# Linear attention: key products from rounded parts and rests, and a second right side rounded on VectorE

**Trace summary.** The page is one execution under the profiler, slowest core; times in us unless marked ns, Lnnn a source line. Parts: engine busy times, 40 slices in busy tenths (PEclk is TensorE's granted clock), DMA queues, the critical chain, the costliest instruction groups (busy, mean ns, idle before and its releaser), DMA issues. The chain is left out here.

```text
span 770.5 us, 15760 instructions; the slowest of 8 cores (763.4 to 770.5 us)
## 1 busy us (share of the span) xinstructions
PE 665.1 (86%) x6081; PEld 567.9 (74%) x6081; DVE 537.8 (70%) x958; ACT 440.4 (57%) x994; POOL 388.4 (50%) x395
## 2 busy tenths in 40 slices
PE   5995955567989999999999999999999988749995
PEld 4663844356779888798888887888878877648885
DVE  2684457376887988888878888898788843355554
ACT  1443526253776776767767677686677735324441
POOL 2341603153466666656667666667675544235440
PEclk9998976577999999999999999999999969958998
DMA  8700000513032240341513404314133000830000
GB/s 249 239 1 1 1 0 11 105 42 83 7 91 38 61 97 8 91 59 40 97 25 75 97 2 97 57 42 97 20 80 70 15 14 15 130 48 1 0 1 28
DMA packets 23353, 43.09 MB, mean 56 GB/s; under 512 B 4848, under 2 KB 11120, under 8 KB 22512
## 3 DMA queue, kind: packets, MB, share of 16 engines
q1 hardware_dynamic: 23280, 42.09, 24.6%
HBM read 41.46 MB, written 0.62 MB: 55 GB/s over the span
## 5 line engine op out<-in xcount | busy, mean ns | idle before, releaser
L1360 DVE SCALAR_TENSOR_TENSOR conv_out<-delta_banks,taps_head,conv_out 128x510 f32<-128x510 f32 (+2 forms) x192 | 139.8, 741 | 5.5 <-ACT conv_out L1165 3.0
L1418 DVE TENSOR_TENSOR y<-delta_banks,c_level 128x512 f16<-128x512 f32 x112 | 77.7, 694 | 51.3 <-PE delta_banks L1648 51.0
L1382 DVE TENSOR_TENSOR delta_matrices<-delta_banks,decay 128x768 f32<-128x768 f32 x64 | 58.1, 948 | 20.6 <-PE delta_banks L1597 20.6
L1165 ACT ACTIVATE conv_out<-delta_banks,taps_head 128x512 f32<-128x512 f32 x64 | 43.8, 686 | 43.6 <-PE delta_banks L1547 42.6
L1077 POOL TENSOR_TENSOR y_cols_low<-XT,y_cols_high 128x1024 fp32r<-128x1024 f32 x14 | 33.1, 2363 | 55.8 <-ACT y_cols_high L1191 55.8
L1266 ACT ACTIVATE x<-delta_banks 128x512 f16<-128x512 f32 x80 | 47.3, 591 | 21.0 <-PE delta_banks L1666 20.9
L1547 PE MATMUL delta_banks<-XT_high,w_kqv_high 128*128 128x512 f32 x128 | 56.2, 439 | 1.7 <-POOL w_kqv_low L1037 1.7
L1665 PE MATMUL delta_banks<-y,t 128*128 128x64 f16 x640 | 50.3, 196 | 7.7 <-DVE y L1418 7.6
L1665 PEld LDWEIGHTS delta_banks<-y,t 128*128 128x128 f16 x640 | 42.1, 99 | 19.4 <-DVE y L1418 11.0
L1271 ACT ACTIVATE t<-delta_banks 128x512 f16<-128x512 f32 x80 | 48.2, 602 | 11.9 <-PE delta_banks L1666 11.9
L1547 PE MATMUL delta_banks<-XT_high,w_kqv_low 128*128 128x512 f32 x128 | 51.7, 404 | 0.0
(11 more groups left out here) (225 smaller groups left out, 2142.6 us busy)
## 6 DMA issues: line engine op xcount, KB each, us to landing
decays_spread<-decay_scratch SPq DMA_DIRECT2D x16, 768.0 KB, 9.1
w_kqv_head<-in_w_in SPq DMA_DIRECT2D x16, 512.0 KB, 10.3
w_z_head<-in_w_in SPq DMA_DIRECT2D x16, 256.0 KB, 8.2
w_out_head<-in_w_out SPq DMA_DIRECT2D x16, 256.0 KB, 9.4
up_words<-in_pg SPq DMA_DIRECT2D x1, 1024.0 KB, 10.1
up_words<-in_pu SPq DMA_DIRECT2D x1, 1024.0 KB, 13.1
up_words<-in_pd SPq DMA_DIRECT2D x1, 1024.0 KB, 15.1
delta_matrices<-in_sg SPq DMA_DIRECT2D x8, 128.0 KB, 5.8
```

The lines of the kernel that those rows point to most:

```text
L1165: a.activation(cv[:, ct, :], bank[:, PB[ct], :], ACT.Copy, scale=cw[:, m % 2, ct, 3:4]).then_inc(s["conv_scaled"], 1)
L1360: v.scalar_tensor_tensor(acc[:, :, lag:256], raw[:, :, 0:256 - lag], cw[:, m % 2, ct, 3 - lag:4 - lag], acc[:, :, lag:256], ALU.mult, ALU. ...
L1382: v.tensor_tensor(MP2[:, m % 3, 2 * b:2 * b + 2, part, :], bank[:, PB[K + part], 0:384].unsqueeze(1).to_broadcast([P, 2, 384]), D[:, 2 * b ...
L1418: v.tensor_tensor(Y16[:, lv, :, :].rearrange("p g (b two s) -> p g b two s", two=2, s=1 << lv)[:, :, :, 0, :], bank[:, YB, :].rearrange("p ...
```

**Starting point.**

| what | value |
|---|---|
| time, median of 3 runs (lowest to highest) | 771.28 us (769.77 to 771.43) |
| the profiled execution: its own time / span of its slowest core | 772.68 us / 770.5 us |
| spans of the eight cores | 763.4 to 770.5 us |
| busy: TensorE matmul / weight load / VectorE / ScalarE / GpSimd | 665.1 / 567.9 / 537.8 / 440.4 / 388.4 us |
| the same from 211 to 616 us (405 us) | 386.3 / 339.2 / 337.3 / 291.4 / 260.8 us |

**Reference program.**

```python
q = l2norm(silu(conv(x @ Wq))) / sqrt(128); k = l2norm(silu(conv(x @ Wk))); v = silu(conv(x @ Wv))
for t in range(256):                      # per sequence and value head
    state = state * exp(g_t)
    delta = (v_t - state @ k_t) * beta_t
    state = state + outer(delta, k_t)
    o_t   = state @ q_t
y = norm_w * rms_normed(o) * silu(x @ Wz);  out = y @ Wout
```

**Change tried.** Keys and queries are each split into a rounded part (`KQH`, fp32r) and the rest (`KQL`, fp32r), which lie side by side. ScalarE makes the rounded parts, VectorE the rest of the keys, GpSimd the rest of the queries. The key products are then three passes, high by high, high by low and low by high, accumulated in PSUM, and one matmul has the key and the query columns together. The order of the blocks in the results, decays and seeds is turned about to fit. `round_v` goes from ScalarE to VectorE, right behind the sum. The first half of TensorE's gate is cut in two, and one part goes ahead of `turn_sums`. The core of the diff (the new names of semaphores and the exchanged block numbers are left out):

```diff
...
         kn = sb("k_unit", [P, 512])
+        KQH, KQL = sb("kq_high", [P, 2, 2, 256], F32R), sb("kq_low", [P, 2, 2, 256], F32R)
         aspread = sb("decays_spread", [P, 4, 384])
...
                 ks = slice(2 * b, 2 * b + 2)
-                g.tensor_tensor(D[:, ks, 256:384], aspread[:, ks, 256:384], D[:, ks, P - 1:P].to_broadcast([P, 2, P]), ALU.mult).then_inc(s["off_done"], 1)
+                g.tensor_tensor(D[:, ks, 256:384], aspread[:, ks, 256:384], D[:, ks, 255:256].to_broadcast([P, 2, P]), ALU.mult).then_inc(s["off_done"], 1)
+
+            def q_low(m):
+
+                pool.wait_ge(s["q_high"], m + 1)
+                g.tensor_tensor(KQL[:, :, 1, :], cv[:, Q, :].rearrange("p (b t) -> p b t", b=2), KQH[:, :, 1, :], ALU.subtract).then_inc(s["q_low"], 1)
             def keep_left(n):
...
                 rnorm(0)
+                q_low(0)
                 for b in range(2):
...
                 later(kqv_low)
+                ahead(q_low)
                 output(wo_low)
...
                              bias=c["eps10"][:, 0:1]).then_inc(s["qadd_done"], 1)
+            def q_high(m):
+
+                if m:
+                    act.wait_ge(s["kk_done"], m * 2)
+                a.activation(KQH[:, :, 1, :], cv[:, Q, :].rearrange("p (b t) -> p b t", b=2), ACT.Copy).then_inc(s["q_high"], 1)
+
+            def k_high(m):
+                act.wait_ge(s["k_unit"], m + 1)
+                a.activation(KQH[:, :, 0, :], kn[:, :].rearrange("p (b t) -> p b t", b=2), ACT.Copy).then_inc(s["k_high"], 1)
+
             def keep_v(m, half):
...
                 a.activation(W0[:, :], bank[:, WB, :], ACT.Copy).then_inc(s[name + "_kept"], 1)
-
-            def round_v(h):
-                act.wait_ge(s["v2_kept"], h + 1)
-                a.activation(VR1[:, :], VT2[:, h % 2, 1, :], ACT.Copy).then_inc(s["v2_rounded"], 1)
             def keep_whole(n, lv):
...
                 silu(0, V1)
+                q_high(0)
+                k_high(0)
                 for half in range(2):
...
                 ahead(scale_out, V1)
-                solving(round_v)
                 now(keep_x, 2)
...
                 ahead(silu, V0)
+                ahead(q_high)
                 now(keep_x, 3)
...
                 now(z_high)
+                ahead(k_high)
                 now(keep_t, 4)
...
                 gate(last, 1)
-                round_v(last)
                 y_high(before)
...
                 v.tensor_tensor(kn[:, :], bank[:, PB[K], :], cv[:, K, :], ALU.mult).then_inc(s["k_unit"], 1)
+            def k_low(m):
+                dve.wait_ge(s["k_high"], m + 1)
+                v.tensor_tensor(KQL[:, :, 0, :], kn[:, :].rearrange("p (b t) -> p b t", b=2), KQH[:, :, 0, :], ALU.subtract).then_inc(s["k_low"], 1)
+
             def matrices(m, b):
...
                         dve.wait_ge(s["o_done"], (m - 2) * 2)
+                parts = bank[:, PB[K]:PB[K] + 2, :].rearrange("p g n -> p (g n)").rearrange("p (s r t) -> p s r t", r=2, t=P)
                 for part in range(2):
-                    v.tensor_tensor(MP2[:, m % 3, 2 * b:2 * b + 2, part, :], bank[:, PB[K + part], 0:384].unsqueeze(1).to_broadcast([P, 2, 384]),
-                                    D[:, 2 * b:2 * b + 2, :], ALU.mult).then_inc(s["mp_done"], 1)
+                    v.tensor_tensor(MP2[:, m % 3, 2 * b:2 * b + 2, part, :].rearrange("p k (s t) -> p k s t", s=3), parts[:, 1:4, part, :].unsqueeze(1).to_broadcast([P, 2, 3, P]),
+                                    D[:, 2 * b:2 * b + 2, :].rearrange("p k (s t) -> p k s t", s=3), ALU.mult).then_inc(s["mp_done"], 1)
             def gain_input(h):
...
                 v.tensor_tensor(rows, bank[:, WB, :], rows, ALU.add).then_inc(s["v2_kept"], 1)
+                dve.wait_ge(s["v2_kept"], h + 1)
+                v.tensor_copy(VR1[:, :], rows).then_inc(s["v2_rounded"], 1)
             def front():
...
                 unit_k(0)
+                k_low(0)
                 matrices(0, 0)
...
                 ahead(scan, 2)
+                ahead(k_low)
                 output(gated, 0)
...
                 if b == 0:
-                    pe.wait_ge(s["k_unit"], m + 1)
-                    pe.wait_ge(s["silu_done"], m * 4 + Q + 1)
+                    pe.wait_ge(s["k_low"], m + 1)
+                    pe.wait_ge(s["q_low"], m + 1)
                 else:
                     pe.wait_ge(s["mp_done"], m * 4 + 2)
-                o = b * 256
-                for r, rhs in ((0, kn[:, :]), (1, cv[:, Q, :])):
-                    parts = bank[:, PB[K + r], 0:384].rearrange("p (s t) -> p s t", s=3)
-                    t.matmul(parts[:, 0:3:2, :], kn[:, o:o + P], rhs[:, o:o + 256].rearrange("p (s t) -> p s t", s=2), start=True, stop=True)
-                    last = t.matmul(parts[:, 1, :], kn[:, o + P:o + 256], rhs[:, o + P:o + 256], start=True, stop=True)
+                first_rows = bank[:, PB[K] + 1, :].rearrange("p (s r t) -> p r s t", s=2, r=2)
+                last_rows = bank[:, PB[K], 256:512]
+                for n, (rows, cols) in enumerate(((KQH, KQH), (KQH, KQL), (KQL, KQH))):
+                    t.matmul(first_rows, rows[:, b, 0, 0:P], cols[:, b, :, :].rearrange("p r (s t) -> p r s t", s=2), start=n == 0, stop=n == 2)
+                for n, (rows, cols) in enumerate(((KQH, KQH), (KQH, KQL), (KQL, KQH))):
+                    last = t.matmul(last_rows, rows[:, b, 0, P:256], cols[:, b, :, P:256], start=n == 0, stop=n == 2)
                 last.then_inc(s["kk_done"], 1)
...
                 last.then_inc(s["out_done"], 1)
+            def gate_part(h, j, kk):
+
+                if kk == 0:
+                    if j == 0:
+                        pe.wait_ge(s["z_low"], h + 1)
+                    if h + 2 < N:
+                        pe.wait_ge(s["conv_done"], (h + 2) * 4 + V0 + j + 1)
+                    else:
+                        pe.wait_ge(s["v_kept"], N * 2)
+                        pe.wait_ge(s["added"], max(h - 1, 0) * 2)
+                for k, (a, b) in enumerate(((wzH, XH), (wzH, XL), (wzL, XH))):
+                    ins = t.matmul(bank[:, 6 + j, :], a[:, kk, j * P:j * P + P], b[:, kk, :], start=kk == 0 and k == 0, stop=kk == 1 and k == 2)
+                if kk:
+                    ins.then_inc(s["z_done"], 1)
+
             def gate(h, j):
-
-                if j == 0:
-                    pe.wait_ge(s["z_low"], h + 1)
-                if h + 2 < N:
-                    pe.wait_ge(s["conv_done"], (h + 2) * 4 + V0 + j + 1)
-                else:
-                    pe.wait_ge(s["v_kept"], N * 2)
-                    pe.wait_ge(s["added"], max(h - 1, 0) * 2)
                 for kk in range(2):
-                    for k, (a, b) in enumerate(((wzH, XH), (wzH, XL), (wzL, XH))):
-                        ins = t.matmul(bank[:, 6 + j, :], a[:, kk, j * P:j * P + P], b[:, kk, :], start=kk == 0 and k == 0, stop=kk == 1 and k == 2)
-                ins.then_inc(s["z_done"], 1)
+                    gate_part(h, j, kk)
             def level_left(n, lv):
...
                 now(level_left, 3)
+                solving(gate_part, 0, 0)
                 ahead(turn_sums)
-                solving(gate, 0)
+                solving(gate_part, 0, 1)
                 now(level_right, 3)
...
```

More of the change, by code:

```diff
@@ L791, in sync_store @@
         for tt in range(self.NT):
-            sp.dma_start(self.scratch[tt // 2, :, tt % 2, :], self.rows[tt * 32:tt * 32 + 32, 0, :]).then_inc(self.s_scratch, 16)
+            sp.dma_start(self.scratch[tt // 2, :, 1 - tt % 2, :], self.rows[tt * 32:tt * 32 + 32, 0, :]).then_inc(self.s_scratch, 16)
         for tt in range(1, self.NT, 2):
@@ L937, in linear_attention @@
         names = ("kqv_loaded taps_loaded0 taps_loaded1 z_loaded out_loaded out_high out_low y_high y_low kqv_high kqv_low z_high z_low cols proj conv_scaled conv_step conv_done silu_done "
-                 "pair ones spread scanned off_done left_kept sq_done ss_done ss_kept ss_turned norm_done qadd_done rnorm rk_cast k_unit v_turned v_kept kk_done mp_done m16_done "
+                 "pair ones spread scanned off_done left_kept sq_done ss_done ss_kept ss_turned norm_done qadd_done rnorm rk_cast k_unit q_high q_low k_high k_low v_turned v_kept kk_done mp_done m16_done "
                  "seeded minus_i z_done zs_done y_ready y_masked t_first xt_ready x_kept t_kept w0a w0a_kept r1 r1_kept c1 "
@@ L1029, in seeds @@
                 for t in range(2):
-                    ins = g.affine_select(seed[:, :, t * P:t * P + P], nbs[:, t, :].unsqueeze(2).to_broadcast([P, 4, P]), [[0, 4], [1, P]],
+                    ins = g.affine_select(seed[:, :, (1 - t) * P:(2 - t) * P], nbs[:, t, :].unsqueeze(2).to_broadcast([P, 4, P]), [[0, 4], [1, P]],
                                           ALU.is_equal, 0.0, base=0, channel_multiplier=-1)
@@ L1093, in minus_i @@
                 for half in range(2):
-                    blk = MP2[:, n % 3, :, 0, half * P:half * P + P]
+                    blk = MP2[:, n % 3, :, 0, (1 - half) * P:(2 - half) * P]
```

(8 more changed lines are left out.)

**Effect.** Slower: a run takes 5.0% more time than it did.

The kernel became slower: median 810.28 us of 4 runs (806.40 to 826.14) against 771.36 us, a ratio of 1.050 (95% interval 1.046 to 1.054), some 39 us. The longest run, and some of the experiments', had one die at a lower clock; the ratios here leave such runs out, so an experiment is told by its ratio and by the time of its profiled execution. The profiled execution of the changed kernel took 810.48 us, with a span of 808.8 us.

The account below looks back on a forecast made before the run. TensorE was taken to bound the middle heads; 0.6 - 0.2 - 0.25 - 0.34, about -0.2 us a head, gives -3 over 16 heads, and the first head costs about 1 more: net -2 to -3, 768.7 us, range 760 to 776.

Parts of the forecast that it names:

- the rest of the queries has room on GpSimd: Each head's query subtraction on GpSimd: claimed to have room there, with no time added to the sum.
- the rest of the keys adds 0.6 us in front of one wait of TensorE: Key subtraction on VectorE, ahead of the mask TensorE waits for: 0.71 us less some overlap, so 0.6 a head added.
- the rest of the change saves 0.8 us a head: Savings on TensorE in each head: 0.2 us second batch's key products, 0.25 rounding, 0.34 wait for sum-of-squares rows.
- 0.2 us for the second batch of key products: TensorE's key products, second batch of each head: six rounded passes take about 1.1 us instead of 1.31, 0.2 less.
- 0.34 for the wait for the sums of squares: TensorE's wait for the sum-of-squares rows, 0.34 us a head: should go, with half a gate standing before it.
- rounding the second right side on VectorE gives back 0.25 us a head: TensorE's 0.66 us wait a head for the rounded right side: 0.25 back, as VectorE rounds right after the sum.
- The clock was not in the sum: Middle heads: the prediction took TensorE as running at full clock and had no term for a fall.
- the three rounded passes are shorter than the float32 products: One batch's key products on TensorE: about 1.1 us as rounded passes against 1.31, 0.2 less, twice a head.
- the first batch's saving: The 0.2 us saved on each head's first key products: claimed lost, as the wait for the mask grows by it.
- The way to slower that the prediction named: VectorE, with two more operations a head, falls behind at other masks too: 0.4 us lost a head, 777 us; slower 0.28.

**Why the prediction was wrong.**

The prediction was 768.7 us, 2 to 3 us faster; the kernel takes 810.28, 5.0% longer. The main cause is that the two new subtractions, the rest of the queries on GpSimd and the rest of the keys on VectorE, delay VectorE's chain ahead of TensorE: the second by its own time, the first because VectorE's operations with two SBUF inputs wait for GpSimd's. With both subtractions left out after the first head the ratio to before falls from 1.050 to 1.002. With GpSimd's alone left out it is 1.012, with VectorE's alone 1.013. These shares do not add up. A middle step at full clock took 31.07 us before the change, 31.34 with neither subtraction, 31.93 with the keys' alone, 31.99 with the queries' alone and 32.97 with both, so the two together cost 0.39 us more than their sum; and of these kernels only the one with both had TensorE's clock fall in the middle steps. Over twelve middle steps 22.8 us are the longer step and 14.5 us the clock.

**That the rest of the queries has room on GpSimd: this is the step that failed.** It has room on its own engine, which is half idle, but not beside VectorE. It lasts 1.63 us and pushes the next GpSimd operation onto a VectorE scan (the running product of the decays), which then lasted 1.75 us instead of 1.10, and the next after that onto the subtraction for the keys, 1.03 us instead of 0.66. The scan itself is unchanged, and its mean rose from 731 ns before the change to 1044, with 926 when this subtraction was left out. Without that one GpSimd operation a step fell from 32.97 to 31.93 us.

**That the rest of the keys adds 0.6 us in front of one wait of TensorE:** by itself it did. With the queries' rest left out it took 0.66 us, and a step was 0.59 us longer with it than without. What failed is that the two subtractions were priced apart. Beside the other one it took 0.97 us in the mean, and behind the delayed scans it was itself late for the key products: 1.2 us of waiting a head that the prediction did not have, and 1.2 instead of 0.2 at VectorE's mask behind them.

**That the rest of the change saves 0.8 us a head:** the prediction took off 0.2 us for the second batch of key products, 0.25 for the rounding and 0.34 for the wait for the sums of squares. With both subtractions left out a step took 31.34 us, 0.27 more than before the change. The scans waited for GpSimd then too (926 ns), TensorE's wait for the mask was 0.93 us instead of 0.21, and this, with the rounding below, took back what the passes and the sums gave. Which piece of the change moved the scans onto GpSimd's operations stays open.

**That rounding the second right side on VectorE gives back 0.25 us a head:** it cost about as much. The rounding takes 0.80 us in the mean and 0.88 beside GpSimd's scaling of rows, against 0.63 on ScalarE, and TensorE's wait went from 0.68 to 0.93 us. With that rounding alone put back the kernel took 806.28 us, with the clock falling in every middle step instead of seven of twelve.

**The clock was not in the sum.** Two waits of 1.2 us, 1.3 us apart, were followed by the half clock in seven of twelve middle steps, 14.5 us in all. With useless matmuls in those two waits the granted clock of the middle was 1.00 instead of 0.96 and the kernel took 797.47 us. The Trainium skill (TensorE: Matmul & The Clock Gate, The HAM clock gate) calls the throttled state the default, which activity releases. The trace agrees as far as this: with more activity the clock no longer fell. Why the same two waits bring it down in seven steps and not in the other five stays open.

**What held:** the three rounded passes are shorter than the float32 products. One batch's key products went from 1.31 to about 1.15 us (1.1 predicted), the first batch's saving was lost in the wait behind it, and the wait for the sum-of-squares rows went from 0.34 us a head to almost nothing. The latter needed no divided gate: with the first half of the gate made whole again this wait was 0.8 us in the whole span, against 5.5 before the change. That kernel took 795.38 us, faster than the changed one although its step at full clock was longer (33.20 us), because its clock stayed full; its two long waits stood 2.6 us of work apart, but that this is the reason is not shown.

**The way to slower that the prediction named**, VectorE falling behind with two more operations, was the right engine; its 0.4 us a head were 1.9 us, and 3.3 to 4.8 where the clock fell.

The sum of a middle step without a fall of the clock: TensorE's waits rose from 1.2 to 3.5 us, its key products gave back about 0.3, which makes the measured 31.07 to 32.97 us.

**What to carry to other kernels.**

Price an operation that is put on GpSimd by what VectorE does at that time, not by GpSimd's idle share: here a VectorE operation with two SBUF inputs ended about half a microsecond after the GpSimd one beside it, however early it began. Moving an operation in the order can move the collision to the next such operation, as the gate made whole did here. A place to try is a stretch where VectorE reads PSUM; no run here tried it. And where TensorE was busy all through, a new wait can cost twice, once as itself and once as the slower matmuls behind it: two waits of 1.2 us, 1.3 us apart, did so in seven steps of twelve, while with the keys' subtraction left out, and one wait of 1.6 us there, the clock stayed full.

**What the runs showed of the hardware.**

- A VectorE operation with two SBUF inputs that shared time with a GpSimd one ended 0.54 us behind it in three cases of one step, and so did, at 0.55, the 2.24 us scan with the gate whole (432.20 against 431.65). GpSimd waits likewise: before the change its rest of the output weights took 1.63 us in the mean, and 1.29 in the changed kernel, where it came first and the scan waited.
- Operations with one operand in PSUM were not slowed: 0.66 and 0.67 us beside the added GpSimd operation.
- More matmuls made the kernel about 13 us faster, by keeping the granted clock of the middle at 1.00 instead of 0.96.
